# Output matrices added in pairs on VectorE before the fold of M into Wo

**Profiler page.** One profiled execution on the slowest core, in us unless ns is written; L12 is line 12 of the kernel. 1 busy time (PEld: TensorE's weight loads), 2 busy tenths in 40 slices (PEclk: granted clock), 3 DMA queues, 4 the chain that ended last, 5 costly groups with the idle time before them and its releaser, 6 DMA issues.

```text
span 847.4 us, 10309 instructions
## 1 busy us (share of the span) xinstructions
PE 788.8 (93%) x3920; PEld 541.6 (64%) x3920; DVE 494.2 (58%) x913; ACT 373.1 (44%) x639; POOL 247.1 (29%) x216
## 2 busy tenths in 40 slices
PE   4999998899999899999899899999999999999984
PEld 3558887777787678777788555655545453345773
DVE  4455875445312455544476787787877777153654
ACT  3344556232333423321534345555555656785112
POOL 0114556554365664432500300022001003020124
PEclk9999999999999999999999899999999999999998
DMA  9712001422223222210000110001000000000011
GB/s 330 308 64 113 1 1 38 165 75 85 102 75 112 74 93 94 74 38 2 0 2 2 52 39 3 1 3 49 2 1 1 2 1 2 12 0 1 1 38 62
DMA packets 11697, 44.86 MB, mean 53 GB/s; under 512 B 1952, under 2 KB 2848, under 8 KB 10368
## 3 DMA queue, kind: packets, MB, share of 16 engines
q1 hardware_dynamic: 11648, 44.21, 14.7%
HBM read 41.84 MB, written 2.10 MB: 52 GB/s over the span
## 4 chain that ended last, share of the span: by engine, by line
PE 75%; DVE 11%; issue 4%; ACT 4%; POOL 3%; DMA 1%; SPq 1%; POOLq 0%; ACTq 0%; PEldq 0%; DVEq 0%
PE psum L1153 10%; PE psum L1155 9%; PE psum L1154 9%; PE psum L1393 9%; PE psum L1405 8%; PE psum L1293 8%; DVE hid_lo L576 6%; PE psum L1158 6%; PE psum L1213 3%; PE psum L1182 3%; PE psum L1184 3%; PE psum L1183 3%; PE psum L1296 2%; PE psum L1396 2%; DMA wo_raw<-in_wo 1%
## 5 line engine op out<-in xcount | busy, mean ns | idle before, releaser
L989 ACT ACTIVATE probs<-psum 128x512 f32<-128x512 f32 x288 | 164.6, 602 | 122.9 <-PE psum L1393 80.4
L679 DVE TENSOR_REDUCE rowmax<-psum 128x1 f32<-128x512 f32 (+3 forms) x304 | 186.5, 657 | 52.6 <-PE psum L1296 35.1
L1008 POOL TENSOR_TENSOR rstd<-ve,mhalf 128x1 f32<-128x1 f32 x64 | 37.3, 582 | 349.3 <-DVE ve L500 341.1
L1393 PE MATMUL psum<-qt,kt 128*128 128x512 f32 x288 | 127.9, 464 | 4.7 <-ACT probs L989 3.9
L576 DVE TENSOR_TENSOR hid_lo<-hid,hid_hi 128x512 fp32r<-128x512 f32 x28 | 75.3, 2690 | 94.4 <-ACT hid_hi L800 94.4
L1293 PE MATMUL psum<-kt,qt 128*128 128x512 f32 (+3 forms) x384 | 126.9, 389 | 0.3
L1043 POOL TENSOR_TENSOR wf_lo<-wf_raw,wf_hi 128x1536 fp32r<-128x1536 f32 x28 | 98.5, 3517 | 85.3 <-ACT wf_hi L800 85.2
L800 ACT ACTIVATE wf_hi<-wf_raw 128x1536 fp32r<-128x1536 f32 x28 | 41.6, 1486 | 132.8 <-PE psum L1155 127.2
L1393 PEld LDWEIGHTS psum<-qt,kt 128*128 128x128 f32 x288 | 53.9, 191 | 70.9 <-ACT probs L989 59.5
L1182 PE MATMUL psum<-mt_hi,wf_hi 128*128 128x512 f32 x224 | 87.7, 391 | 2.0 <-POOL wf_lo L1043 1.7
L1184 PE MATMUL psum<-mt_hi,wf_lo 128*128 128x512 f32 x224 | 87.2, 389 | 0.0
(11 more groups left out here) (154 smaller groups left out, 1323.7 us busy)
## 6 DMA issues: line engine op xcount, KB each, us to landing
wf_raw<-in_wf SPq DMA_DIRECT2D x28, 768.0 KB, 4.3
wo_raw<-in_wo SPq DMA_DIRECT2D x9, 1024.0 KB, 9.5
x<-in_x SPq DMA_DIRECT2D x8, 256.0 KB, 11.1
wq_raw<-in_wq SPq DMA_DIRECT2D x4, 512.0 KB, 7.4
out<-x SPq DMA_DIRECT2D x8, 256.0 KB, 2.0
we_raw<-in_we SPq DMA_DIRECT2D x4, 382.0 KB, 4.0
wkv_raw<-in_wkv SPq DMA_DIRECT2D x1, 1088.0 KB, 4.9
qbias<-in_c_qbias SPq DMA_DIRECT2D x1, 768.0 KB, 6.4
```

Source lines behind the costliest of these rows:

```text
L679: dve.tensor_reduce(rowmax[:, b, part, q, j:j + nh], s1_bank(use)[:, 0:nh * kw].rearrange("p (h k) -> p h k", h=nh), X, ALU.max)\
L989: act.activation(probs[:, use % P_BUFS, :], s2_bank(use), ACT.Exp).then_inc(p_ready, 1)
L1393: ins = pe.matmul(dst, kt[:, p, cols(kb)], qt[:, 4 * g:4 * g + 4, cols(t)], start=True, stop=not diagonal, skip_group_check=True)
```

**Starting point.**

| what | value |
|---|---|
| time, median of 3 runs | 848.21 us (845.97 to 849.87) |
| the profiled execution: its time, its span | 849.18 us, 847.4 us |
| mean granted TensorE clock | 0.984 |
| PE busy | 788.8 us (93% of the span) |
| DVE busy | 494.2 us (58%) |
| ACT busy | 373.1 us (44%) |
| GpSimd (POOL) busy | 247.1 us (29%) |
| chain of waits: PE, DVE, ACT | 75%, 11%, 4% of the span |

**Task.**

```python
q_sel = sig_q[:, :, ::G, :]                                # G = 4, D = 128, 8 heads left
num = jnp.einsum('bshd,hde->bshe', q_sel, M)
den = jnp.einsum('bshd,hd->bsh', q_sel, z)[..., None] + EPS
retrieved = num / den
out_heads = jnp.repeat(retrieved, G, axis=2)               # every head is used four times
output = out_heads.reshape(b, s, H * D) @ Wo.T
```

**Modification.** For heads 2 to 7 DVE adds the first two of the head's four 128x512 matrices to the last two, in place, in one instruction of 128x1024 elements. PE then does two matmuls for the head instead of four, and waits for `wo_paired` where it waited for the DMA. Heads 0 and 1 stay as they were. In DVE's order the sums stand in step 0 after `sigma` (heads 2, 3), in step 1 after `q_bias` (head 4) and after `sigma` (heads 5, 6), and in step 2 after `q_bias` (head 7).

```diff
+PAIRED_FROM = 2
...
+            def pair_wo(h):
+
+                dve.wait_ge(wo0_in[h % WO_BUFS], 16 * (h // WO_BUFS + 1))
+                w = wo0_raw[:, h % WO_BUFS]
+                dve.tensor_tensor(w[:, 0:2], w[:, 0:2], w[:, 2:4], ALU.add).then_inc(wo_paired, 1)
...
                 if i < NT:
                     q_bias(i)
+                if i == 1:
+                    pair_wo(4)
+                if i == 2:
+                    pair_wo(7)
                 for h in range(first, min(first + 2, last)):
                     mw_low(h)
                 if i + 2 < NT:
                     pre_norm(0, i + 2)
                 if i < NT:
                     sigma(i)
+                if i == 0:
+                    pair_wo(2)
+                    pair_wo(3)
+                if i == 1:
+                    pair_wo(5)
+                    pair_wo(6)
                 for h in range(first + 2, last):
                     mw_low(h)
...
                     for h in range(HEADS_AT[i], HEADS_AT[i + 1]):
-                        pe.wait_ge(wo0_in[h % WO_BUFS], 16 * (h // WO_BUFS + 1))
+                        terms = G0
+                        if h >= PAIRED_FROM:
+                            pe.wait_ge(wo_paired, h - PAIRED_FROM + 1)
+                            terms = 2
+                        else:
+                            pe.wait_ge(wo0_in[h % WO_BUFS], 16 * (h // WO_BUFS + 1))
                         if h >= 2:
                             pe.wait_ge(mw_ready, h - 1)
-                        for g in range(G0):
+                        for g in range(terms):
                             ins = pe.matmul(Y0[h % 2], m_raw[:, h], wo0_raw[:, h % WO_BUFS, g],
-                                            start=(g == 0), stop=(g == G0 - 1), skip_group_check=True)
+                                            start=(g == 0), stop=(g == terms - 1), skip_group_check=True)
                         ins.then_inc(mw_done, 1)
```

More of the change, by code:

```diff
@@ L349, in build @@
         wq_hi_ready, wq_ready = map(sem, ("wq_hi_ready", "wq_ready"))
-        mw_done, mw_hi_ready, mw_ready = map(sem, ("mw_done", "mw_hi_ready", "mw_ready"))
+        wo_paired, mw_done, mw_hi_ready, mw_ready = map(sem, ("wo_paired", "mw_done", "mw_hi_ready", "mw_ready"))
         q0_done, q0_ready, q0_exp, q0_relu, sig_ready, prod_ready, den_ready, sig_scaled = map(
```

**Effect.** Change in run time: -0.54%.

The changed kernel takes 844.63 us (median of 20 runs, 841.34 to 850.12) against 849.11 us of the kernel before (20 runs, 845.75 to 851.54): a ratio of 0.9946, with a 95% interval of 0.9928 to 0.9964. That is 4.5 us less.

The account below looks back on a forecast made before the run. The prediction took PE to bound this part of the kernel: 10.3 us saved less waits of 1.5, 0.6 and 1.0 gives 7.2 us at most, 6.7 expected. It forecast 841.5 us, range 838.5 to 846.0 us.

Parts of the forecast that it names:

- 10.3 us leave PE: Fold in steps 1 and 2: halving the matmuls of six heads takes 6 x 1.72 = 10.3 us off PE.
- the lead stays afterwards: Behind step 2: PE is the pace again and keeps the lead won before; no separate size given.
- the 6.7 us that I expected: Whole kernel: net gain expected with small shifts in issue, from a sum of 7.2 us at most.
- The price of the sums: DVE, steps 0 to 2: six sums of 128x1024 at 1.22 us each, 7.3 us in all, with room on average.
- The wait before head 4: PE waits for head 2's low part, behind step 1's bias addition (about 36.6 us) and head 4's sum: 1.5 us lost.
- The last wait: PE's wait for head 7's low part, behind ACT's two activations and DVE's sigma: grows to about 2.3 us, 1.0 more.
- The wait before head 7: PE waits before head 7 for the low part of head 5: 0.6 us lost.

**Why the prediction was right in direction and range, and too large in size.**

**The main cause.** The kernel became 4.5 us faster because twelve matmuls of about 0.86 us left PE in a stage where PE was busy without a break (29.2 of 29.2 us). That stage is measured from ACT's first exponential of the queries to the issue of the first transfer of FFN weights, which waits for the last low part of MW (a head's M times its output matrices). With the matmuls of six heads halved and no sums made at all, this stretch fell from 36.47 to 28.09 us. In the changed kernel it is 32.36 us: DVE's six sums take half of the gain back. That is 4.1 us shorter than before, and the medians moved by 4.5, which their interval leaves open between 3.1 and 6.1. The sums turn the stage from one bound by PE into one where DVE (27.8 of 29.1 us busy) and PE (with its pauses) end together.

**What held.** I forecast 841.5 us, with a range of 838.5 to 846.0, and 844.63 was measured. I gave 0.82 to faster by over 0.5%; it is 0.54%, and the interval (0.36% to 0.72%) holds 0.5%. It was right that 10.3 us leave PE; that PE would wait before head 4, before head 7 and before the first product with MW; and that the lead stays afterwards: it was 4.2 us at the end of the stage, 4.2 at 135 us and 4.5 at 400 us in the traces. Of the 6.7 us that I expected some 4.1 to 4.5 came. Three terms of the sum were too small or missing and one was too large, so the errors partly cancelled: 3.5 us one way, 1.0 the other.

**The price of the sums was mis-sized.** I took each sum at 1.22 us, 7.3 in all. They took 11.5 us. The two pairs of sums that stand behind `sigma`, the last step of DVE's nonlinearity on the queries, run beside GpSimd's product of `sig` and `z`, which `sigma` releases. There two sums took 4.55 us instead of 2.44 and the product 3.31 instead of 2.40. With the product made to wait for the sums, they took 2.35 us per pair and the product 2.4.

**The wait before head 4 was mis-sized.** I forecast 1.5 us, it was 2.97. The bias addition of step 1, with head 4's sum and the low part of head 2 behind it, started at 38.27 us and not at 36.6, as the first pair of sums took 2.1 us more than I had given it.

**A term was missing: the clock.** Right after that pause head 4's four records took 3.40 us, with a granted clock of 0.56 of full speed from 41.3 to 44.7 us, that is, half clock for most of it; with PE kept busy by other products through the pause they took 1.96 us at full clock. That is 1.4 us. Pairing head 4 was worth nothing here: with that head back at four matmuls, and its sum left out, the pause was 2.77 us, the clock stayed up, eight records took 3.67 us, and the stretch was 32.37 us against 32.36.

**The last wait did not grow.** I expected the wait before the first product with MW to grow by 1.0 us. It was 1.5 us before and after, since PE's pauses had delayed the last head's matmuls about as far as `sigma`. With no sums made it did grow, to 2.84 us, so the step was right for a PE that is not held up. The wait before head 7 was 1.27 us, not 0.6. So the sum that was 10.3 - 1.5 - 0.6 - 1.0 = 7.2 reads by measured terms 10.3 - 2.97 - 1.4 - 1.27 = 4.7. The stretch gained 4.1; the 0.6 us between them were not traced to a wait.

**Why no single term explains the loss.** By step 2 two rows of work arrive within 0.8 us of each other: PE's (the fold begins 24.15 us after the first exponential) and DVE's (the denominator of tile 1 at 23.35). Taking only the collision away made DVE 1.95 us earlier and left the stretch at 32.33 us. Taking only PE's pause and low clock away made PE 1.45 us earlier and left it at 32.96. Both together gave 30.63. The remaining 2.5 us to the kernel without sums are what the sums still cost once GpSimd's product is made to wait for them.

**What the Trainium skill says of it.** The Trainium skill, "SBUF — State Buffer", section "SBUF: two separate sides", describes the ports that VectorE and GpSimd share as an exclusive lock: the engine that starts first holds them for the whole instruction, and a VectorE operation with two SBUF inputs needs it against a GpSimd operation that reads SBUF. The trace agrees: GpSimd's product began at 30.79 us beside the first sum (30.63 us) and ended at 34.10, its own 2.4 us plus the 0.9 for which that sum still ran; the second sum, begun at 31.76, took 3.42 us and ended 1.1 us after the product, about its own 1.22.

**What stays open.** Whether the chip lowers PE's clock after a pause could not be foretold from the length of the pause (below), and each kernel has one trace, so how often the fall before head 4 happens in the other executions is not known. A placement of the sums that gives back the other 2.5 us was not looked for; the one other placement tried, with the first two sums ahead of `sigma`, made the stretch 1.7 us longer (34.10 us): both waited for their DMA, and PE had a late start and a 3.82 us pause before head 7.

**What to carry to other kernels.**

Work taken off a bound engine and given to an idle one costs what the new place costs: read off which engine runs beside it (two VectorE inputs in SBUF beside GpSimd's work can take 3.4 us instead of 1.2), and what in the receiving engine's order the bound engine waits for next. Add the clock to the price of each wait that the change gives TensorE. When two rows of work end together, a fix of one shows nothing; test them also both at once. Measure a stretch of the trace that the change ends in rather than the whole time, and end it late enough: with GpSimd's product alone made to wait, a stretch that ended at the last low part was unchanged (32.33 us), while 7 us later PE was 1.4 us behind, as its clock had fallen after the last wait.

**What the runs showed of the hardware.**

- VectorE and GpSimd shut each other out when a VectorE sum has both inputs in SBUF and GpSimd multiplies two tiles from SBUF (the sum 3.42 us instead of 1.22). A low part, which reads PSUM and SBUF, was not slowed beside the same product: 0.69 us, the product 2.40 us.
- TensorE's granted clock fell after some short pauses. Behind 2.97 us it was 0.56 (four records in 3.40 us instead of 1.96), behind 3.82 us 0.55 (3.61 us), behind 2.28 us 0.61 (11 products in 4.37 us instead of 2.6), behind 2.84 us 0.70 (2.70 us), behind 2.75 us 0.75 (2.53 us), and behind 2.14 us 0.75 over the next 6.8 us. It did not fall behind 2.77 us, nor behind the 1.87 us that eight of the nine kernels show before the transposes of tile 2.
- Nor does the length decide it. Before the first product with MW, one and the same place, the clock was 0.61 to 0.63 in the next 4 us behind pauses of 2.84 and 2.85 us (with GpSimd's product alone made to wait, and with filling products placed between head 4's sum and its matmuls), and 1.00 behind 2.84 us in the kernel without sums. What decides is open.
